# Sparsemax weights taken from a second, turned set of scores, with tau added by a matmul

## What was changed

The clip of the scores in place (`dve_clip`) and their 32 transposes per tile are dropped. Instead TensorE computes the scores again with keys on partitions (kT as weights, queries moving), leaving the sum in PSUM open. VectorE writes the last u to u_out; TensorE turns it (uT), and a matmul with a 0/1 matrix `pick` adds the right row of uT to each turned score. The evictions to aT take max(x, 0) as they copy. q_bd and kT get a second buffer each, since they are needed until two passes later; these and `pick` share the memory of the second wdn buffer, so the first load of that buffer comes after the last tile's weights. In PASS, flag and attend2 now stand ahead of the second scores of the first batch, then tau, then update0.

```diff
 PASS = [
-    ("M", "sums00"), ("C", "turn2"), ("M", "sums01"), ("B", "flag"), ("B", "clip0"), ("M", "update0"), ("C", "attend2"),
-    ("B", "clip1"), ("B", "weights0"), ("M", "sums10"), ("B", "weights1"), ("F", "stats"), ("C", "proj"),
+    ("M", "sums00"), ("C", "turn2"), ("M", "sums01"), ("B", "flag"), ("C", "attend2"), ("B", "again0"), ("B", "tau"), ("M", "update0"),
+    ("B", "weights0"), ("B", "again1"), ("M", "sums10"), ("B", "weights1"), ("F", "stats"), ("C", "proj"),
...
-    "flag": {"fl": 3},
+    "flag": {"fl": 3}, "tau": {"uT": 3},
...
+        spare = wdn[1][:, :, :].rearrange("p f d -> p (f d)")
+        q_bd = [sb("q_bd", [P, KC, BT, 2, L])[:, :, :, :, :],
+                spare[:, 1024:1536].rearrange("p (c b h q) -> p c b h q", c=KC, b=BT, h=2)]
+        kT = [sb("kT", [P, KC, BT * LC])[:, :, :], spare[:, 0:1024].rearrange("p (c n) -> p c n", c=KC)]
+        pick = spare[:, 1536:2048].rearrange("p (n m) -> p n m", m=P)
+        u_out = sb("u_out", [P, G, 32])
+        uT = sb("uT", [P, P])
...
+        loads_q = [(wq, w_d("wq")), (bqk, a["bqk"]), (parity, a["parity"]), (ident, a["ident"]), (pick, a["pick"]), (bor, a["bo"])]
...
         def pe_back(pe, step, t, i):
...
+            if step in ("again0", "again1"):
+
+                b = int(step[-1])
+                for g in range(G):
+                    wait_free(pe, f"t{b * G + g}", t)
+                for c in range(KC):
+                    for kk in range(2):
+                        for g in range(G):
+                            n, k = (c * 2 + kk) * P, b * LC + kk * P
+                            mm(ps(f"t{b * G + g}")[:, n:n + P], kT[i][32 * g:32 * g + 32, c, k:k + P],
+                               q_bd[i][32 * g:32 * g + 32, c, b, :, :].rearrange("p h q -> p (h q)"), start=(c + kk == 0), stop=False)
+            if step == "tau":
+                pe.wait_ge(*due("tau", t))
+                wait_free(pe, "uT", t)
+                nc.tensor.transpose(ps("uT")[:, 0:P], u_out[:, :, :].rearrange("p g n -> p (g n)"), ident[:, :]).then_inc(*filled("uT"))
             if step in ("weights0", "weights1"):
 
                 b = int(step[-1])
-                pe.wait_ge(*due("clip", t, b + 1))
-                for g in range(G):
-                    m = b * G + g
-                    wait_free(pe, f"t{m}", t)
-                    for c in range(KC):
-                        for kk in range(2):
-                            n = (c * 2 + kk) * P
-                            last = nc.tensor.transpose(ps(f"t{m}")[:, n:n + P],
-                                                       s_sb[i][:, b, 2 * g + c, kk * P:(kk + 1) * P], ident[:, :])
-                    last.then_inc(*filled(f"t{m}"))
+                if b == 0:
+                    pe.wait_ge(*read_out("uT", t))
+                for c in range(KC):
+                    for g in range(G):
+                        last = mm(ps(f"t{b * G + g}")[:, c * LC:(c + 1) * LC].rearrange("p (k q) -> p k q", q=P),
+                                  pick[32 * g:32 * g + 32, b * KC + c, :],
+                                  uT[32 * g:32 * g + 32, :].unsqueeze(1).to_broadcast([32, 2, P]), start=False, stop=(c == KC - 1))
+                        if c == KC - 1:
+                            last.then_inc(*filled(f"t{b * G + g}"))
...
-                    act.activation(flat3(aT[:, m, :, :, :]), ps(f"t{m}")[:, :], ACT.Copy).then_inc(*emptied(f"t{m}"))
+                    act.activation(flat3(aT[:, m, :, :, :]), ps(f"t{m}")[:, :], ACT.Relu).then_inc(*emptied(f"t{m}"))
...
         def dve_back(dve, step, t, n, i):
-            if step in ("clip0", "clip1"):
-                if step == "clip0":
-                    dve_general_run(dve, t, i)
-                dve_clip(dve, int(step[-1]), t, i)
+            if step == "tau":
+                dve_general_run(dve, t, i)
+                dve.sem_inc(sem("tau"), 1)
+                dve.wait_ge(*full("uT", t))
+                if after_first(t):
+                    dve.wait_ge(*full("t7", t - 1))
+                dve.tensor_copy(uT[:, :], ps("uT")[:, 0:P]).then_inc(*emptied("uT"))
...
-                    dve.tensor_copy(flat3(aT[:, m, :, :, :]), ps(f"t{m}")[:, :]).then_inc(*emptied(f"t{m}"))
+                    dve.tensor_scalar(flat3(aT[:, m, :, :, :]), ps(f"t{m}")[:, :], 0.0, 0.0, ALU.max, ALU.add).then_inc(*emptied(f"t{m}"))
...
-        def dve_clip(dve, b, t, i):
-            for j in range(NJ):
-                last = dve.tensor_scalar(s_sb[i][:, b, j, :], s_sb[i][:, b, j, :], u_it[:, EVALS, b, j:j + 1], 0.0, ALU.add, ALU.max)
-            last.then_inc(sem("clip"), 1)
...
         def pool_first_experts(pool):
             parted(pool)
-            for e in range(2):
-                pool_expert(pool, e, e)
+            pool_expert(pool, 0, 0)
+            pool_up(pool, 1, 1)
...
+        def pool_before_last(pool):
+
+            pool.wait_ge(*full("t7", T - 1))
+            pool_down(pool, 1, 1)
+            pool_scatter(pool, 0, end=EARLY)
...
+    pick = np.zeros((P, BT * KC, P), np.float32)
+    for n in range(BT * KC):
+        pick[n::32, n, :] = 1.0
```

More of the change, by code:

```diff
@@ L93, in level @@
     return sum(LEVELS[:it]) + k + 1
-PER = {"update_step": sum(LEVELS), "start_step": 2 * STARTS, "stats": 2, "clip": 2,
+PER = {"update_step": sum(LEVELS), "start_step": 2 * STARTS, "stats": 2,
        "sum_act": 2 * EVALS, "sum_dve": 2 * EVALS, "off_step": 3}
-ZEROED = 6
+ZEROED = 7
 PARTS = [(0, T - 1), (T - 1, T)]
@@ L178, in program @@
         xn1T = sb("xn1T", [P, KC, P])
-        q_bd = sb("q_bd", [P, KC, BT, 2, L])
-        kT = sb("kT", [P, KC, BT * LC])
+        wup = [sb(f"wup{i}", [P, KC, DFF]) for i in range(2)]
+        wdn = [sb(f"wdn{i}", [P, FC, D]) for i in range(2)]
+        spare = wdn[1][:, :, :].rearrange("p f d -> p (f d)")
[5 more added lines that the diff above has]
+        uT = sb("uT", [P, P])
         vz = [sb(f"vz{i}", [P, 2 * BT, 2, D]) for i in range(2)]
@@ L250, in program @@
         results = nc.dram_tensor("results", (reach * P, D), F32).ap()
-        wup = [sb(f"wup{i}", [P, KC, DFF]) for i in range(2)]
-        wdn = [sb(f"wdn{i}", [P, FC, D]) for i in range(2)]
         x_d = a["x"].rearrange("(t p) d -> t p d", p=P)
@@ L263, in w_d @@
             return a[name].rearrange("(c p) n -> p c n", p=P)
-        loads_q = [(wq, w_d("wq")), (bqk, a["bqk"]), (parity, a["parity"]), (ident, a["ident"]), (bor, a["bo"])]
+        loads_q = [(wq, w_d("wq")), (bqk, a["bqk"]), (parity, a["parity"]), (ident, a["ident"]), (pick, a["pick"]), (bor, a["bo"])]
         loads_kv = [(wk, w_d("wk")), (wv, w_d("wv")), (bvr, a["bv"])]
@@ L373, in pe_front @@
                         last = mm(ps(f"s{m}")[:, c * LC:(c + 1) * LC],
-                                  q_bd[32 * g:32 * g + 32, c, b, :, :].rearrange("p h q -> p (h q)"),
-                                  kT[32 * g:32 * g + 32, c, b * LC:(b + 1) * LC], start=True, stop=True)
+                                  q_bd[i][32 * g:32 * g + 32, c, b, :, :].rearrange("p h q -> p (h q)"),
+                                  kT[i][32 * g:32 * g + 32, c, b * LC:(b + 1) * LC], start=True, stop=True)
                     last.then_inc(*filled(f"s{m}"))
@@ L496, in flat3, with act_front @@
             return x.rearrange("p a b c -> p (a b c)")
-        def act_front(act, step, t, i):
+        def act_front(act, step, t, n, i):
             if step == "norm":
@@ L507, in act_front @@
                     act.wait_ge(*full(f"k{c}", t))
[L508 to L511, removed]
+                    if c == 0 and not (isinstance(n, int) and n == 0):
+                        act.wait_ge(*full("t7", t - 2))
+                    act.activation(kT[i][:, c, :], ps(f"k{c}")[:, :], ACT.Identity, bias=bqk[:, KC + c:KC + c + 1]).then_inc(*emptied(f"k{c}"))
             if step.startswith("scores"):
@@ L609, in dve_front @@
                 dve.wait_ge(*full("q", t))
[L610 to L613, removed]
+                if not (isinstance(n, int) and n == 0):
+                    dve.wait_ge(*full("t7", t - 2))
+                masked_queries(dve, q_bd[i], "q", bqk).then_inc(*emptied("q"))
             if step in ("v0", "v1"):
@@ L709, in dve_evals, with by_group @@
             last.then_inc(sem("sum_dve"), 1)
+        u_rows = u_out[:, :, 0:BT * KC].rearrange("p g (b c) -> p b g c", c=KC)
+        def by_group(x):
+            return x.rearrange("p (b g c) -> p b g c", b=BT, c=KC)
         def dve_update(dve, it, t):
@@ L740, in dve_update @@
             ready = READY[it] - 1
-            dve.tensor_tensor(after, u, step, op=ALU.subtract).then_inc(sem("update_step"), 1)
+            if it < EVALS - 1:
+                dve.tensor_tensor(after, u, step, op=ALU.subtract).then_inc(sem("update_step"), 1)
+            else:
+                if after_first(t):
+                    dve.wait_ge(*full("uT", t - 1))
+                dve.tensor_tensor(u_rows, by_group(u), by_group(step), op=ALU.subtract).then_inc(sem("update_step"), 1)
```

(20 more changed lines are left out.)

## What the kernel has to compute

```python
def sparsemax(x):
    ...
    tau = jnp.take_along_axis(cssv, k - 1, axis=-1) / k.astype(x.dtype)
    return jnp.clip(x - tau, 0.0)
...
qh = _split_heads(q @ Wq + bq)
kh = _split_heads(k @ Wk + bk)
vh = _split_heads(v @ Wv + bv)
scores = jnp.einsum('bhqd,bhkd->bhqk', qh, kh) * scale
attn = sparsemax(scores)
out = jnp.einsum('bhqk,bhkd->bhqd', attn, vh)
...
x = x + xattn(layernorm(x), ctx, ctx)
x = x + window_attn(layernorm(x))
x = x + moe(layernorm(x))
```

## Where the time went without the edit

| | |
|---|---|
| time, median of 3 runs | 730.28 us (728.5 to 730.31) |
| the profiled execution | 730.8 us, span 729.1 us |
| mean granted TensorE clock | 0.795 of full speed |
| PE busy (matmul) | 494.4 us, 68% |
| DVE busy (VectorE) | 405.7 us, 56% |
| ACT busy (ScalarE) | 358.6 us, 49% |
| POOL busy (GpSimd) | 169.8 us, 23% |

### Its profile

How to read it: one execution, slowest core, us unless ns; L and a number is a source line. 1 busy time by engine, 2 the same in 40 slices (tenths; PEclk the granted TensorE clock), 3 DMA queues, 4 the chain that set the end, 5 groups by cost and what they waited for, 6 DMA issues and landing times.

```text
span 729.1 us, 13411 instructions
## 1 busy us (share of the span) xinstructions
PE 494.4 (68%) x4092; PEld 417.5 (57%) x4093; DVE 405.7 (56%) x1541; ACT 358.6 (49%) x1145; POOL 169.8 (23%) x299
## 2 busy tenths in 40 slices
PE   2636388588488488458869766386616999979940
PEld 1424366566366376345757555375416999979930
DVE  1364868878877887766987986844440111101113
ACT  0279578678569569556767766621201122211100
POOL 3300512321320511502312321201460011010025
PEclk9956597598798798669669859688556999999975
DMA  7100520100100100793000000000020445370114
GB/s 232 36 1 1 195 74 0 38 2 0 38 2 1 37 2 3 256 349 121 2 1 2 1 2 1 1 2 0 30 87 30 146 157 188 114 259 29 44 46 141
DMA packets 32743, 48.71 MB, mean 67 GB/s; under 512 B 3744, under 2 KB 25248, under 8 KB 32672
## 3 DMA queue, kind: packets, MB, share of 16 engines
q1 hardware_dynamic: 23904, 24.28, 10.2%
q0 software_dynamic: 5888, 20.97, 8.2%
q10 hardware_dynamic: 2880, 2.62, 1.1%
HBM read 29.65 MB, written 18.22 MB: 66 GB/s over the span
## 4 chain that ended last, share of the span: by engine, by line
PE 39%; issue 17%; DVE 14%; POOL 13%; ACT 9%; DMA 4%; DVEq 1%; SPq 1%; POOLq 0%; ACTq 0%
PE bank L1045 9%; PE bank L1055 8%; ACT junk L581 6%; PE bank L406 5%; PE bank L393 3%; POOL guess L812 3%; PE bank L460 3%; DVE scores L794 2%; DVE st_scores L694 2%; PE bank L323 2%; POOL scores L1159 2%; PE bank L349 2%; DVE junk L707 2%; POOL a L840 2%; PE bank L341 2%
## 5 line engine op out<-in xcount | busy, mean ns | idle before, releaser
L581 ACT ACTIVATE junk<-scores,u_it 128x256 bf16<-128x256 f32 x440 | 217.0, 502 | 39.6 <-POOL u_it L816 31.7
L707 DVE SCALAR_TENSOR_TENSOR junk<-scores,u_it,zeros 128x256 bf16<-128x256 f32 x200 | 93.6, 517 | 10.2 <-issue 7.0
L581 ACT ACTIVATION_READ_ACCUMULATOR junk<-scores,u_it 128x1 f32 x440 | 85.8, 195 | 0.0
L1045 PE MATMUL bank<-xn1T,wup 128*128 128x128 f32 x608 | 75.6, 286 | 5.6 <-issue 5.6
L1045 PEld LDWEIGHTS bank<-xn1T,wup 128*128 128x128 f32 x608 | 75.2, 202 | 7.3 <-issue 6.4
L1061 ACT ACTIVATE scores<-bank 128x512 f32<-128x512 f32 x38 | 22.7, 597 | 113.1 <-PE bank L1045 113.1
L1055 PE MATMUL bank<-wdn,scores 128*128 128x256 f32 x304 | 68.9, 380 | 0.0
L460 PE MATMUL bank<-ident,a 128*64 128x128 f32 x128 | 28.4, 415 | 56.8 <-POOL a L840 56.8
L393 PE MATMUL bank<-ident,scores 128*128 128x128 f32 x256 | 46.1, 364 | 23.6 <-DVE scores L794 23.6
L1055 PEld LDWEIGHTS bank<-wdn,scores 128*128 128x128 f32 x304 | 56.3, 190 | 7.0 <-issue 0.2
L393 PEld LDWEIGHTS bank<-ident,scores 128*128 128x128 f32 x256 | 44.1, 197 | 25.1 <-issue 14.2
(11 more groups left out here) (149 smaller groups left out, 953.6 us busy)
## 6 DMA issues: line engine op xcount, KB each, us to landing
wup<-in_upT POOLq DMA_DIRECT2D x8, 1024.0 KB, 5.5
wdn<-in_downT POOLq DMA_DIRECT2D x8, 1024.0 KB, 8.0
lists<-zeros SPq DMA_DIRECT2D x1, 8192.0 KB, 27.4
ctxT<-in_ctxT SPq DMA_DIRECT2D x8, 512.0 KB, 3.8
results<-zeros SPq DMA_DIRECT2D x1, 3968.0 KB, 38.9
xn<-lists SPq DMA_DIRECT2D x20, 128.0 KB, 2.1
results<-xn ACTq DMA_DIRECT2D x20, 128.0 KB, 1.8
xin<-in_x SPq DMA_DIRECT2D x8, 128.0 KB, 2.1
```

The source lines that it names most:

```text
L581: last = act.activation(junk[:, b, j, :], s_sb[i][:, b, j, :], ACT.Relu, bias=u_it[:, it, b, j:j + 1], accum_out=f_it[:, it, b, j:j + 1])
L707: last = dve.scalar_tensor_tensor(out=junk[:, b, j, :], in0=s_sb[i][:, b, j, :], scalar=u_it[:, it, b, j:j + 1], in1=zeros[:, :], op0=ALU. ...
L1045: last = mm(bank[f // 4][:, (f % 4) * P:(f % 4 + 1) * P], wup[i][:, kk, f * P:(f + 1) * P], xeT[:, kk, :], start=(kk == 0), stop=(kk == KC ...
```

## Forecast, written ahead of the run

The chain at each pass head, ending in the attention matmuls, was taken to bound the kernel: +0.7 us a pass, 5 us in eight, about 1 us for loading pick, 2 us back for lighter VectorE: 734 us, range 722 to 747.

## On the chip

Run time went up by 5.0%.

The changed kernel takes 767.08 us (764.55 to 767.51), before 730.29 us: ratio 1.0496, 95% interval 1.0469 to 1.0524. It is 37 us slower.

A forecast was written before the change was run, and what follows sets the result against it.

The forecast's parts named there:

- The head of a pass sets the pace, and TensorE gains nothing there: Pass head: one chain leads to the attention matmuls; new matmuls take 2.7 us a half, what the transposes took.
- 1.5 us for a half's second scores and 1.2 us for its pick matmuls: Pass head, TensorE: 16 small matmuls taken at 1.5 us and 8 wide ones at 1.2 us for each half.
- The price of 1.17 us: Measured time of the old scores of four heads, 8 matmuls in four row groups, for the same number of columns.
- Evicted at 264.3 against attend at 263.65: End of the pass head: second half filled at 263.0 and evicted at 264.3, set against the old attend at 263.65.
- +0.7 us a pass: Net loss forecast at each pass head, 5 us in eight passes.
- The second half can't begin before all four banks are read: Pass head, between halves: a cost, since the transposes had followed the evictions bank by bank.
- The round trip of tau costs 0.8 us: Pass head: tau goes through TensorE and VectorE, adding about 0.8 us, estimated from the short hops.
- The clip is 2.2 us on the chain, and the o2T eviction takes the place of it: Pass head: first half's clip, 2.2 us, leaves the chain; the first half instead waits for o2T's eviction at 255.45.
- 2 us back for the lighter VectorE: Whole kernel: 2 us credited for VectorE's smaller load, about 4.4 us of clips removed per pass.
- the case of 718 us: Strongest rival: four row groups overlap fully, saved VectorE work shortens its full stretch 1.5 us a pass; faster overall 0.25.
- If the row groups don't overlap, near 750 us: Slower rival at the pass heads: small matmuls don't overlap, the kernel ends near 750 us; no chance of its own.
- the prediction's own 1.3 us a half: Pass head: time added to each half if the matmuls of the row groups don't overlap.

## Looking back

### Why the change made the kernel slower, and where the prediction failed

Main cause: at the head of each of the eight passes the change puts a longer chain on TensorE than the clip and transposes it takes away. From the read of the flag to the attention matmuls a typical head takes 16.0 us in place of 11.8, all heads together 123.1 in place of 92.9 us: 30 of the 36.7 us by which the span grew. The new matmuls come in four stretches: second scores and pick matmuls of the first half, then the same of the second. The chain is long by two terms, each shown by a run that takes it away.

- The missing overlap. The pick matmuls finish all four PSUM banks of a half at about the same time, and the second half uses the same banks, so TensorE stood still for 1.4 us while they were evicted, and for 1.2 us once more before proj (the output projection of the self attention), whose bank is one of them. The transposes had filled bank after bank while others were read. With the second half in banks of its own the kernel took 739.0 us, 28 us less. Of these 21.9 us lie in the heads, and a typical head fell from 16.0 to 13.55 us with the clock at 0.50 in both; the 6 us outside the heads weren't followed.
- The low clock. Each stretch took 2.09 us (the last 1.93) where the granted clock was 0.50 (1.2 GHz), and 1.0 to 1.2 us where it was 1.00 (2.4 GHz). In the changed kernel nearly all ran at the lower level. With extra matmuls that gave TensorE more to do it took 750.2 us, 17 us less, while the kernel before gained only 5 us by the same. The one head that was at the high level throughout fell from 14.9 to 11.6 us. But the extra matmuls left the clock low in three of the eight heads. Why it is low in one head and high in another isn't shown; in the changed kernel it was low already under attend2 (the self attention's matmuls just ahead of the new ones) in four of six heads, and in the kernel before in two of six.

The two gains are not parts of one sum: with both the kernel took 735.0 us, still 5 us above before.

The prediction was 734 us (722 to 747), slower; it was slower, by 37 us instead of 4. Point by point:

- The head of a pass sets the pace, and TensorE gains nothing there: right. The rest of a pass grew by 5.1 us in seven passes, which the prediction put at nothing. With the extra matmuls it fell to 309.0 us from 316.5, below the 311.4 of the kernel before, so part of this too seems to go with TensorE's clock (0.804 on average in that run, 0.758 with the change alone); it isn't shown.
- 1.5 us for a half's second scores and 1.2 us for its pick matmuls: this is the step that failed. They took 2.09 us each, the last stretch 1.93. The price of 1.17 us was read from a stretch late in a pass, at the high clock, and the prediction gave no thought to the clock that the new work would meet. In the head measured this is worth 1.5 us in the first half and 1.1 us in the second, 2.6 us of the 3.6 by which the head (attend 16.0 us behind the flag) missed the forecast (12.45). The time from the start of the second scores to attend shows the same: 8.85 us were forecast and 12.4 us measured. In the same head of a run where all four stretches met the high clock (the self attention's result put in another bank, 744.8 us) it was 8.6 us; there second scores of 1.2 us in place of 1.5 made up for the error of the next point.
- Evicted at 264.3 against attend at 263.65: an error in the sum. It sets the end of an eviction against the start of attend. In the kernel before the last eviction ended at 262.54, and proj and 1.1 us lay between it and attend. Like with like the prediction's own prices give +1.8 us a pass in place of +0.7, 14 us in eight and 743 us (an estimate). In the changed kernel attend came 2.2 us behind the last pick matmuls, where 1.3 us had been counted for the eviction alone: 0.9 us of the miss.
- The second half can't begin before all four banks are read: right, 1.4 us of standstill, against 1.3 forecast. As it was counted, it is nearly no part of the miss, though it is a main part of the loss.
- The round trip of tau costs 0.8 us: right, 0.79 us from the end of the second scores to the first pick matmul.
- The clip is 2.2 us on the chain, and the o2T eviction takes the place of it: right in both. With the clip alone left out of the kernel before it took 706.6 us, 23 us less, 18.4 of them in the heads, 2.3 us a head; in the changed kernel the second scores start 3.63 us behind the flag where the transposes had started at 3.82. (The expectation written for that run said 2 to 6 us and was wrong: it took the o2T eviction to hold the transposes too, while it holds only those into bank 6.)
- 2 us back for the lighter VectorE, and 1.5 us a pass in the case of 718 us: neither is seen. VectorE has 32 us less to do, but it waits 41 us for the turned tau and 36 us for filled banks instead, and the time between the heads grew by 5.1 us. With the clip left out of the kernel before, that time was 313.3 us against 311.4, so a lighter VectorE shortened nothing there.
- If the row groups don't overlap, near 750 us: not what happened, and by the prediction's own 1.3 us a half it would be 755. They overlap: 8 instructions on two row groups and 16 on four took 1.14 and 1.17 us. The Trainium skill, in "TensorE: Matmul & The Clock Gate", section "Part 3: Packing small matmuls — row/col tiling", says that small matmuls on different tiles of the array run concurrently. The traces agree.

The range failed because both ends used prices at the high clock. An estimate from the head above: 2.6 us in eight heads are 21 us, and 767 less 21 is 746, just inside the range. The Trainium skill, in "TensorE: Matmul & The Clock Gate", section "What's actually happening", describes a gate with the two levels 1.2 and 2.4 GHz that starts low and is raised by activity. The rows of 0.50 and 1.00 agree on the levels; that extra work raised the clock in some heads and not in others shows that here the rule alone doesn't tell which level a stretch meets.

### What to carry to other kernels

Price new TensorE work at both clock levels, and give a range whose bad end is the lower one. The row of the place where it will run is a start, but not enough: in the kernel before the clock there was 0.51 for the first 3.5 us of the transposes and 1.00 for the rest, in the changed kernel 0.50 for all four stretches. Interleaving matmuls over several PSUM banks makes the banks full at one moment: ask what then overlaps with the evictions, and who else owns those banks. Compare the same event before and after, start with start. A step taken away brings only what the replacement can start earlier: here the clip was worth 23 us, and a set of matmuls that needs a bank still held by another eviction started only 0.2 us earlier.

### What the runs showed of the hardware

- 16 instructions of 256 columns and 32 of 128 columns, both float32 with 32 rows on four row groups, take the same: 2.09 us at a granted clock of 0.50, 1.14 to 1.20 at 1.00. 8 of the former on two row groups took 1.14 us at 1.00 as well. The pick matmuls, with a broadcast moving operand and a sum left open, took 1.15 us at 1.00, no more than the plain ones.
- The same extra matmuls, at the same places of a pass, lifted the clock in some heads and left it low in others (second scores 1.17 us in the fourth head, 2.09 in the third). In the run where the wait for the o2T eviction ahead of the new matmuls was taken away, the clock was up in two whole heads. Their second scores started 1.8 and 2.0 us earlier, but the heads were 5.5 and 5.7 us shorter. Whether the wait's going was the reason isn't shown.
- A float32 transpose of 128x128 took about 0.21 us at a clock of 0.50 or 0.51 (16 in 3.4 us) and 0.14 us at 1.00 (8 in 1.09 us). In the fourth head of the kernel before the clock rose from 0.51 to 1.00 in the middle of 32 transposes, with no other TensorE work in the 2 us before them or among them.
